# Eight slots for tokens and weights of routed rows, and another order behind the last attention tile

## The chip, the cores and the metric

The kernel runs on one core of a Trainium2 chip. Its time is the device time of one execution in microseconds (us); lower is better. The engines are TensorE (PE, with its weight loads as PEld), VectorE (DVE), ScalarE (ACT), GpSimd (POOL) and SyncE (SP, which here only issues DMAs). Each runs its own list of instructions in order, and they meet in semaphores.

## The reference

The input is x of 2 x 2048 tokens by 256 numbers. The kernel computes one transformer block:

```python
x = x + attention(layernorm(x), Wq, Wk, Wv, Wo)   # linear attention, 16 heads, rope, elu+1
x = x + ffn(layernorm(x), norm_scale, w_router, w_up, w_down)

def ffn(x):                       # 8 experts, the best 2 of each token
    xn = rms_norm(x)
    scores, idx = top_k(xn @ w_router.T, 2)
    weights = softmax(scores)
    u, gate = split(moe_linear(xn, idx, w_up))    # [M, 256] -> 2 x [M, 512]
    down = moe_linear(u * silu(gate), idx, w_down)  # -> [M, 256]
    return sum(down * weights) + x
```

## The kernel before

**First stage: attention and routing.** 4096 tokens make 32 tiles of 128. `over_tiles` walks steps n = -3 to 34, and in each step every engine works on several tiles at once: the projections of tile n+2, the attention of tile n, the residual and router scores of tile n-1 (DVE `residual`, `top_values`, `variances`), the second norm of tile n-2 (ACT `second_norm`, which writes the normed row into `rows` and the new residual into `acc`), the softmax weights of a group of tiles (ACT `gap_exp`, DVE `weights_of`), the token numbers (POOL `token_columns`), and the scatter of each token's row into the regions of its two experts (POOL `scatter`, two indirect DMAs a tile, into the DRAM buffer `routed_rows`). Groups have 4 tiles, then 2, and the last four tiles are groups of their own. The order in each step is written out by hand. For the last two tiles (`last_steps`) ACT does the second norm after the evacuations of q. Behind the last tile DVE counts the rows per expert and builds tables (`take_counts`, `tile_counts`, `tile_tables`, `spread_tables`) that say for each tile of routed rows where it starts and which expert it has; SP and ACT store zero rows behind each region (`store_pads`, four each).

**Second stage: routed rows.** 71 tiles of 128 routed rows are processed: 28 pairs of tiles with one expert (56 tiles), and 15 singles. `over_routed` walks all engines through the pair steps (the middle ones in a hardware loop of 4 pairs a turn) and the single steps. Step t of the pairs, by engine:

- SP `load_pair`: loads the 2 x 128 rows of a pair into two of the four slots of `xr` (`rot_parts` in the profile). For pair t it waits until DVE has done the row weights of pair t-2 (`w_step`), as these read the same slots.
- PE `pair_up(t, 0)` (24 matmuls, L1774: gate, then up product of the first half of the hidden numbers), `pair_transposes(t+1)` (L1758), `pair_up(t, 1)` (24), `pair_down(t-1)` (24, L1740). Each float32 operand is split into a high and a low float16 part, so each product is three matmuls.
- ACT: silu of a gate (L734), high parts (L740, L748).
- DVE: `pair_hidden` (L1287: up times silu; `hid`, called attn in the profile), the low parts `pair_rows_low` (L1280) and `pair_hidden_low` (L1292), `row_weights` of the two tiles (L1266, L1268, L1270: is the tile's expert this row's first; copy of the token number into `token_of`; the weight into `w_row`), and `weigh` (L1275: down product times weight, into `y`, also called attn).
- POOL `add_rows` (L1455): an indirect DMA that adds a tile's 128 rows of `y` to the output rows that `token_of` names. Two tiles of a pair have no token in common and are added at once; everything else is added one after the other: before a pair's additions POOL waits until those of the pair before have landed (`added`), and in the singles before each addition for the one before.

`y`, `token_of` and `w_row` have four slots each (RING), a pair takes two. A DMA of an addition reads `y` and `token_of` until it lands, so DVE waits in `row_weights` for `added` before it overwrites `token_of`:

```python
def row_weights(at0, n, u, landed):
    if not (isinstance(landed, int) and landed < 1):
        dve.wait_ge(added[u % 2], 16 * landed)
```

In a pair step `landed` is t-1: all pairs up to t-2. This wait stands between the first half and the second half of DVE's step. In a single step the order is the same: weights, then product, then `weigh` of the single before.

Of the kernel before, what the change touches and what calls it, by code (L numbers as in the profile page):

```python
# [5 lines left out]
P = 128  # L6
# [13 lines left out]
XRING = 8  # L20
PIECE = 512
# [31 lines left out]
def block_kernel(nc, x, x_t, w_qk, w_v, w_o, w_o_rows, norm_scale_col, rope, norm_scale, w_router, w_up, w_down, consts_f, consts_b,  # L53
# [12 lines left out]
    assert paired <= HALF and singles <= HALF and paired % RING == 0  # L66
# [4 lines left out]
    with ExitStack() as ctx:  # L71
# [144 lines left out]
        w_row = sb("w_row", [P, RING, 1])  # L216
        token_of = sb("token_of", [P, RING, 1], U32)
# [210 lines left out]
        def over_routed(eng, pair_step, single_step):  # L428
# [3 lines left out]
            for t in range(-1, body):  # L432
                pair_step(t, t % 2)
            with eng.Fori(1, whole) as group:
                for k in range(body):
                    pair_step(group * body + k, k % 2)
            for t in range(whole * body, pairs):
                pair_step(t, t % 2)
            single_step(-1, RING - 1)
            pair_step(pairs, pairs % 2)  # L440
            for t in range(singles + 1):
                single_step(t, t % RING)
# [102 lines left out]
        def _(act):  # L545
# [67 lines left out]
            def second_norm(n):  # L613

                b, u, at3 = (n + 1) % 2, n % XRING, (n + 4) % XRING
                act.wait_ge(shift_ready, 2 * n + 2)
                if n >= XRING:
                    act.wait_ge(scattered[u], 32 * (n // XRING))
                if n >= RING:
                    act.wait_ge(acc_stored[n % RING], 16 * (n // RING))  # L620
                nc.scalar.activation(rows[:, u, 0:dim], xin[:, u, 0:dim], ACT.Identity,
                                     bias=shift[:, b, 1:2], scale=inv3[:, at3, 2:3]).then_inc(xn_ready, 1)
# [59 lines left out]
            def step(n):  # L682
# [22 lines left out]
                if alive(n - 2) and last_steps:  # L705
                    second_norm(n - 2)
                if group_ended(n - 2) is not None and last_steps:
                    gap_exp(group_ended(n - 2))
                if alive(n):
# [33 lines left out]
            def pair_step(t, b):  # L743
# [11 lines left out]
            def single_step(t, u):  # L755
# [21 lines left out]
        def _(dve):  # L777
# [384 lines left out]
            def step(n):  # L1162
# [32 lines left out]
                if ended2 is not None:  # L1195
# [17 lines left out]
                if n > -3 and n < tiles + 1:  # L1213
                    variances(n)
                if alive(n + 1):
# [43 lines left out]
            def row_weights(at0, n, u, landed):  # L1259
# [8 lines left out]
                nc.vector.tensor_copy(token_of[:, u, :], xr[:, u, TOKEN:TOKEN + 1].bitcast(U32)).then_inc(w_step, 1)  # L1268
                dve.wait_ge(w_step, 3 * n + 2)
                nc.vector.scalar_tensor_tensor(w_row[:, u, :], is_first[:, u % 2:u % 2 + 1], xr[:, u, W_GAP:W_GAP + 1],  # L1270
                                               xr[:, u, W_SECOND:W_SECOND + 1], ALU.mult, ALU.add).then_inc(w_step, 1)

            def weigh(n, u):
                dve.wait_ge(w_step, 3 * n + 3)
                nc.vector.tensor_scalar(y[:, u, :], ps_down[u % 2][:, 0:dim], w_row[:, u, :], y_unscale[:, :],  # L1275
# [20 lines left out]
            def pair_step(t, b):  # L1296
                if alive_pair(t):
                    pair_hidden(t, b, 0)
# [580 lines left out]
```

## Time and profile before

| | |
|---|---|
| median of 3 runs | 717.88 us (715.96 to 718.94) |
| the profiled execution | 716.17 us, its span 714.0 us |
| mean granted clock of TensorE | 0.974 |
| PE matmuls busy | 623.5 us (87%) |
| DVE busy | 465.9 us (65%) |
| ACT busy | 371.6 us (52%) |
| POOL busy | 332.7 us (47%) |
| additions (L1455) | 71 issues, 1559 ns mean |

The span runs from the first to the last instruction, the execution's own time has 2.17 us more around it. The first stage ends near 350 us, the pairs run from 356 to 630 us, the singles to the end. A number in brackets behind an instruction is the time for which its engine stood idle before it, and what ended that.

### The profile page before, as it was taken

Reading aid. Unit: us, or ns where it says so; the run is one execution under the profiler, and the core shown is the slowest. Engines: PE = TensorE matmul, PEld = TensorE weight load, DVE = VectorE, ACT = ScalarE, POOL = GpSimd, SP = SyncE. Lnnn points to the kernel's source line nnn. Section 1 sums busy time; section 2 is a strip of 40 time slices with the busy share of each in tenths; the row PEclk is TensorE's granted clock in tenths of the full one; section 3 lists DMA queues with packets and bytes.
Section 4 is the critical chain, followed back from the end, with each engine's and each line's share of the span. In section 5 each row is a group of like instructions: output and inputs, shape, how many; then the busy total and the mean of one; then the engine's idle time right before and its main releaser. Section 6 shows DMA issues by size and latency. Waiting matters only on the chain.

```text
span 714.0 us, 17509 instructions
## 1 busy us (share of the span) xinstructions
PE 623.5 (87%) x5204; PEld 457.9 (64%) x5205; DVE 465.9 (65%) x1434; ACT 371.6 (52%) x777; POOL 332.7 (47%) x331
## 2 busy tenths in 40 slices
PE   5999999999889898988189999899899989789992
PEld 3666666666656565655168777777777778656661
DVE  4766667888999999995445555555555555455651
ACT  1699887788877877775233333233333323223330
POOL 2544666767668766765403332233333233343332
PEclk9999999999999999999689999999999999999997
DMA  6755522212222122011403333333333333333321
GB/s 210 303 187 179 205 75 75 75 47 74 69 76 90 57 73 68 31 39 61 149 16 62 56 58 53 59 54 49 59 54 57 53 60 59 55 54 59 60 39 22
DMA packets 42835, 56.79 MB, mean 80 GB/s; under 512 B 5489, under 2 KB 38129, under 8 KB 41745
## 3 DMA queue, kind: packets, MB, share of 16 engines
q0 software_dynamic: 13344, 17.97, 14.7%
q1 hardware_dynamic: 24880, 23.51, 11.8%
q10 hardware_dynamic: 4544, 14.48, 5.6%
q8 instruction: 36, 0.59, 0.3%
q14 instruction: 31, 0.25, 0.1%
HBM read 32.59 MB, written 23.35 MB: 78 GB/s over the span
## 4 chain that ended last, share of the span: by engine, by line
DMA 20%; issue 15%; DVE 13%; PE 9%; ACT 4%; POOL 4%; DVEq 1%; ACTq 1%; POOLq 0%; SPq 0%
DMA out<-attn,token_of 19%; DVE attn L1287 3%; POOL out L1455 2%; ACT phi L740 2%; PE bank L1720 2%; DVE attn L1275 2%; PE bank L1740 2%; PE bank L1774 1%; POOL routed_rows L1408 1%; PE bank L1488 1%; DMA rot_parts<-routed_rows 1%; DVE rows L985 1%; PE bank L1483 1%; PE bank L1585 1%; PE bank L1562 1%
## 5 line engine op out<-in xcount | busy, mean ns | idle before, releaser
L1455 POOL DMA_INDIRECT out<-attn,token_of x71 | 110.7, 1559 | 247.5 <-DVE attn L1275 201.4
L1774 PE MATMUL bank<-v_pad,up_sb 128*128 128x256 f16 x1344 | 158.1, 275 | 1.6 <-DVE v_pad L1280 1.5
L1774 PEld LDWEIGHTS bank<-v_pad,up_sb 128*128 x1344 | 132.0, 99 | 19.2 <-issue 2.9
L740 ACT ACTIVATE phi<-attn 128x512 f16<-128x512 f32 x56 | 35.0, 626 | 106.4 <-DVE attn L1287 106.4
L673 ACT ACTIVATE attn<-bank 128x512 f32<-128x512 f32 x128 | 66.1, 603 | 38.0 <-PE bank L1562 38.0
L1740 PE MATMUL bank<-down_sb,phi 128*128 x448 | 80.0, 279 | 4.4 <-DVE attn L1275 4.4
L1408 POOL DMA_INDIRECT routed_rows<-rows,slot_of x64 | 71.2, 1113 | 17.2 <-issue 15.3
L1488 PE MATMUL bank<-wqk_sb,xT 128*128 128x512 f32 x128 | 63.1, 616 | 2.0 <-DVE rot_parts L871 1.4
L1740 PE MATMUL bank<-down_small,xT 128*128 x224 | 62.1, 277 | 0.0
L1344 POOL TENSOR_TENSOR rot<-rot_parts 128x512 f32<-128x512 f32 x32 | 40.5, 1267 | 32.7 <-DVE rot_parts L871 31.4
L1740 PEld LDWEIGHTS bank<-down_sb,phi 128*128 128x128 f16 x448 | 43.8, 98 | 16.3 <-issue 5.2
L1292 DVE SCALAR_TENSOR_TENSOR xT<-phi,attn 128x512 f16<-128x512 f16 x56 | 38.5, 687 | 20.2 <-ACT phi L740 20.2
L1266 DVE TENSOR_TENSOR is_first<-rot_parts,state 128x1 f32<-128x1 f32 x71 | 11.2, 158 | 60.1 <-DMA out<-attn,token_of 56.6
L748 ACT ACTIVATE v_pad<-bank 128x512 f16<-128x512 f32 x28 | 16.7, 597 | 61.0 <-PE bank L1758 61.0
L1287 DVE SCALAR_TENSOR_TENSOR attn<-bank,hid_scale,q_work 128x512 f32<-128x512 f32 x56 | 41.9, 748 | 9.9 <-PE bank L1774 9.8
L734 ACT ACTIVATE q_work<-bank,unscale 128x512 f32<-128x512 f32 x56 | 38.4, 686 | 18.7 <-PE bank L1774 17.9
L1361 POOL TENSOR_TENSOR kacc<-kacc,phi 128x256 f32<-128x256 f32 x30 | 21.9, 731 | 52.7 <-PE bank L1586 52.7
L1280 DVE SCALAR_TENSOR_TENSOR v_pad<-bank,v_pad 128x512 f16<-128x512 f32 x28 | 19.4, 691 | 40.2 <-ACT v_pad L748 40.2
L1275 DVE TENSOR_SCALAR attn<-bank,w_row,y_unscale 128x256 f32<-128x256 f32 x71 | 36.1, 539 | 13.3 <-PE bank L1740 13.2
L1488 PE MATMUL bank<-wv_sb,xT 128*128 128x264 f32 x128 | 35.4, 400 | 9.8 <-DVE rank_prod L995 9.8
L1562 PE MATMUL bank<-q_work,kT 32*128 32x256 f32 x512 | 36.7, 400 | 7.6 <-ACT q_work L658 7.5
L1488 PEld LDWEIGHTS bank<-wv_sb,xT 128*128 128x128 f32 x128 | 24.1, 194 | 29.4 <-issue 27.2
(187 smaller groups left out, 1337.2 us busy)
## 6 DMA issues: line engine op xcount, KB each, us to landing
up_sb<-w_up ACTq DMA_DIRECT2D x8, 1024.0 KB, 5.2
rot_parts<-routed_rows SPq DMA_DIRECT2D x28, 260.0 KB, 2.8
xin<-x SPq DMA_DIRECT2D x32, 128.0 KB, 2.3
xT<-x_t SPq DMA_DIRECT2D x32, 128.0 KB, 3.1
down_sb<-w_down ACTq DMA_DIRECT2D x8, 512.0 KB, 6.9
out<-acc SPq DMA_DIRECT2D x32, 128.0 KB, 2.3
rot_parts<-routed_rows SPq DMA_DIRECT2D x15, 130.0 KB, 2.2
out<-attn,token_of POOLq DMA_INDIRECT x71, 3.8
```

Source lines behind the costliest of these rows:

```text
L673: nc.scalar.activation(attn[:, g, :, :], ps_scores[g][:, :], ACT.Relu).then_inc(attn_cut, 1)
L740: nc.scalar.activation(pair_hT_high[:, b, h, :, :], hid[:, h, :], ACT.Copy, scale=1 / LOW_SHIFT).then_inc(pair_hT_high_ready, 1)
L1275: nc.vector.tensor_scalar(y[:, u, :], ps_down[u % 2][:, 0:dim], w_row[:, u, :], y_unscale[:, :], ALU.mult, ALU.mult).then_inc(y_ready, 1)
L1287: nc.vector.scalar_tensor_tensor(hid[:, h, :], bank[2 * h + 1][:, :], hid_scale[:, :], sgate, ALU.mult, ALU.mult).then_inc(pair_hid_ready, 1)
L1292: nc.vector.scalar_tensor_tensor(pair_hT_low[:, b, h, :, :], pair_hT_high[:, b, h, :, :], -LOW_SHIFT, hid[:, h, :].rearrange("p (c t) -> p ...
L1344: nc.gpsimd.tensor_tensor(rot[:, :], rot_a[:, :], rot_b[:, :], ALU.add).then_inc(rot_ready, 1)
L1408: pool.indirect_dma_start(out=routed_rows[:, :], out_offset=bass.IndirectOffsetOnAxis(ap=slot_of[:, u, k:k + 1], axis=0), in_=rows[:, u, : ...
L1455: pool.indirect_dma_start(out=out[:, :], out_offset=bass.IndirectOffsetOnAxis(ap=token_of[:, u, :], axis=0), in_=y[:, u, :], in_offset=Non ...
L1488: last = nc.tensor.matmul(dst, lhs(c), rhs(c), start=c == 0, stop=c == chunks - 1)
L1562: last = nc.tensor.matmul(ps_scores[g][:, c * dim:(c + 1) * dim], kT[rows32, c, :], q_pair[rows32, c, :, :], start=False, stop=True, skip_ ...
L1740: last = nc.tensor.matmul(dst, hidden_T, w, start=c == 0 and k == 0, stop=c == HC - 1 and k == 2)
L1774: last = nc.tensor.matmul(dst[:, q * 2 * P:(q + 1) * 2 * P], w[:, part * PIECE + n0:part * PIECE + n0 + P], rows_T[:, b, c, :], start=c == ...
```

## The change

`token_of` and `w_row` get eight slots (WRING), so that a pair's slots come round every fourth pair; `over_routed` passes the slot position modulo 4 (pairs) and 8 (singles). `row_weights` goes to the head of DVE's pair step and waits for additions up to pair t-4 (`landed` t-3). `y` keeps four slots, and the wait that guards it is now in `weigh`. In the singles, `row_weights` keeps its place with a later slot to wait for, and `weigh` waits for the addition four tiles back.

In the first stage: ACT's `second_norm` is split into `normed_rows` and `residual_rows`, and in the last steps `gap_exp` goes between the two; the wait for the store of `acc` is now in front of `residual_rows` alone. DVE's `weights_of` in step n = tiles (32) goes from before the residual of the last tile to behind `variances`. POOL's `token_columns` comes one step earlier and waits for the scatters that read these slots of `rows` before, instead of for `rows` itself.

```diff
 XRING = 8
+WRING = 8
 PIECE = 512
...
     assert experts == 8 and hidden == 512
-    assert paired <= HALF and singles <= HALF and paired % RING == 0
+    assert paired <= HALF and singles <= HALF and paired % WRING == 0
     table_width = HALF + singles
...
         is_first = sb("is_first", [P, 2])
-        w_row = sb("w_row", [P, RING, 1])
-        token_of = sb("token_of", [P, RING, 1], U32)
+        w_row = sb("w_row", [P, WRING, 1])
+        token_of = sb("token_of", [P, WRING, 1], U32)
...
             for t in range(-1, body):
-                pair_step(t, t % 2)
+                pair_step(t, t % 4)
             with eng.Fori(1, whole) as group:
                 for k in range(body):
-                    pair_step(group * body + k, k % 2)
+                    pair_step(group * body + k, k)
             for t in range(whole * body, pairs):
-                pair_step(t, t % 2)
-            single_step(-1, RING - 1)
-            pair_step(pairs, pairs % 2)
+                pair_step(t, t % 4)
+            single_step(-1, WRING - 1)
+            pair_step(pairs, pairs % 4)
             for t in range(singles + 1):
-                single_step(t, t % RING)
+                single_step(t, t % WRING)
...
+                normed_rows(n)
+                residual_rows(n)
+
+            def normed_rows(n):
+
                 b, u, at3 = (n + 1) % 2, n % XRING, (n + 4) % XRING
...
                     act.wait_ge(scattered[u], 32 * (n // XRING))
+                nc.scalar.activation(rows[:, u, 0:dim], xin[:, u, 0:dim], ACT.Identity,
+                                     bias=shift[:, b, 1:2], scale=inv3[:, at3, 2:3]).then_inc(xn_ready, 1)
+
+            def residual_rows(n):
+                b, u = (n + 1) % 2, n % XRING
                 if n >= RING:
                     act.wait_ge(acc_stored[n % RING], 16 * (n // RING))
-                nc.scalar.activation(rows[:, u, 0:dim], xin[:, u, 0:dim], ACT.Identity,
-                                     bias=shift[:, b, 1:2], scale=inv3[:, at3, 2:3]).then_inc(xn_ready, 1)
                 nc.scalar.activation(acc[:, n % RING, :], xin[:, u, 0:dim], ACT.Identity,
...
                 if alive(n - 2) and last_steps:
-                    second_norm(n - 2)
+                    normed_rows(n - 2)
                 if group_ended(n - 2) is not None and last_steps:
                     gap_exp(group_ended(n - 2))
+                if alive(n - 2) and last_steps:
+                    residual_rows(n - 2)
                 if alive(n):
...
-            def pair_step(t, b):
+            def pair_step(t, q):
+                b = q % 2
                 if alive_pair(t):
...
-            def single_step(t, u):
+            def single_step(t, w):
+                u = w % RING
                 b = u % 2
...
                     table_edges()
-                if ended2 is not None:
+                if ended2 is not None and n != tiles:
                     weights_of(ended2)
...
                     variances(n)
+                if n == tiles:
+                    weights_of(ended2)
                 if alive(n + 1):
...
-            def row_weights(at0, n, u, landed):
+            def row_weights(at0, n, u, w, landed):
...
                                         ALU.is_equal).then_inc(w_step, 1)
-                nc.vector.tensor_copy(token_of[:, u, :], xr[:, u, TOKEN:TOKEN + 1].bitcast(U32)).then_inc(w_step, 1)
+                nc.vector.tensor_copy(token_of[:, w, :], xr[:, u, TOKEN:TOKEN + 1].bitcast(U32)).then_inc(w_step, 1)
                 dve.wait_ge(w_step, 3 * n + 2)
-                nc.vector.scalar_tensor_tensor(w_row[:, u, :], is_first[:, u % 2:u % 2 + 1], xr[:, u, W_GAP:W_GAP + 1],
+                nc.vector.scalar_tensor_tensor(w_row[:, w, :], is_first[:, u % 2:u % 2 + 1], xr[:, u, W_GAP:W_GAP + 1],
                                                xr[:, u, W_SECOND:W_SECOND + 1], ALU.mult, ALU.add).then_inc(w_step, 1)
-            def weigh(n, u):
+            def weigh(n, u, w, landed):
                 dve.wait_ge(w_step, 3 * n + 3)
-                nc.vector.tensor_scalar(y[:, u, :], ps_down[u % 2][:, 0:dim], w_row[:, u, :], y_unscale[:, :],
+                if not (isinstance(landed, int) and landed < 1):
+                    dve.wait_ge(added[u % 2], 16 * landed)
+                nc.vector.tensor_scalar(y[:, u, :], ps_down[u % 2][:, 0:dim], w_row[:, w, :], y_unscale[:, :],
                                         ALU.mult, ALU.mult).then_inc(y_ready, 1)
...
-            def pair_step(t, b):
+            def pair_step(t, q):
+                b = q % 2
                 if alive_pair(t):
+                    dve.wait_ge(pair_loaded[b], 8 * (t - b) + 16)
+                    for i in range(2):
+                        row_weights(2 * t + i, 2 * t + i, 2 * b + i, 2 * q + i, t - 3)
                     pair_hidden(t, b, 0)
...
                     pair_hidden_low(t, b, 0)
-                    dve.wait_ge(pair_loaded[b], 8 * (t - b) + 16)
-                    for i in range(2):
-                        row_weights(2 * t + i, 2 * t + i, 2 * b + i, t - 1)
                     pair_hidden(t, b, 1)
...
                         dve.wait_ge(pair_down_psum, 2 * (t - 1) + i + 1)
-                        weigh(2 * (t - 1) + i, 2 * (1 - b) + i)
-
-            def single_step(t, u):
+                        weigh(2 * (t - 1) + i, 2 * (1 - b) + i, 2 * ((q + 3) % 4) + i, t - 2)
+
+            def single_step(t, w):
+                u = w % RING
                 if alive_single(t + 1):
...
                     dve.wait_ge(rows_loaded[u], 4 * (t - u) + 16)
-                    row_weights(single_column(t), paired + t, u, pairs + t // 2 - 1)
+                    row_weights(single_column(t), paired + t, u, w, pairs + t // 2 - 3)
                     hidden_product(t, u)
...
                     dve.wait_ge(down_psum, t)
-                    weigh(paired + t - 1, (u + 3) % RING)
+                    weigh(paired + t - 1, (u + 3) % RING, (w + 7) % WRING, pairs + (t - 1) // 2 - 1)
...
                 s, first = group_slots(g), group_starts[g]
-                pool.wait_ge(xn_ready, first + group_sizes[g])
+                for m in range(first, first + group_sizes[g]):
+                    if m >= XRING:
+                        pool.wait_ge(scattered[m % XRING], 32 * (m // XRING))
                 nc.gpsimd.tensor_copy(rows[:, s, TOKEN:TOKEN + 1].bitcast(U32),
...
                     rotated(n + 2)
-                if ended2 is not None:
-                    token_columns(ended2)
+                if group_ended(n - 1) is not None:
+                    token_columns(group_ended(n - 1))
                 if alive(n + 1) and alive(n + 3):
...
-            def add_rows(n, u):
+            def add_rows(n, u, w):
                 pool.wait_ge(y_ready, n + 1)
...
                 pool.indirect_dma_start(
-                    out=out[:, :], out_offset=bass.IndirectOffsetOnAxis(ap=token_of[:, u, :], axis=0),
+                    out=out[:, :], out_offset=bass.IndirectOffsetOnAxis(ap=token_of[:, w, :], axis=0),
                     in_=y[:, u, :], in_offset=None, compute_op=ALU.add).then_inc(added[u % 2], 16)
-            def pair_step(t, b):
+            def pair_step(t, q):
+                b = q % 2
                 if alive_pair(t - 1):
...
-                        add_rows(2 * (t - 1) + i, 2 * (1 - b) + i)
-
-            def single_step(t, u):
+                        add_rows(2 * (t - 1) + i, 2 * (1 - b) + i, 2 * ((q + 3) % 4) + i)
+
+            def single_step(t, w):
+                u = w % RING
                 if alive_single(t - 1):
...
                     pool.wait_ge(added[1], 16 * (pairs + (t - 1) // 2))
-                    add_rows(paired + t - 1, (u + 3) % RING)
+                    add_rows(paired + t - 1, (u + 3) % RING, (w + 7) % WRING)
...
-            def pair_step(t, b):
+            def pair_step(t, q):
+                b = q % 2
                 e = expert_of(2 * t) if alive_pair(t) else None
...
-            def single_step(t, u):
+            def single_step(t, w):
+                u = w % RING
                 e = expert_of(single_column(t)) if alive_single(t) else None
```

## Rows read from the trace of the kernel before

**Rows 1.** The chain that ended last, by line (page, part 4: share of the span).

```profile
DMA out<-attn,token_of 19%; DVE attn L1287 3%; POOL out L1455 2%; ACT phi L740 2%; PE bank L1720 2%; DVE attn L1275 2%; PE bank L1740 2%; PE bank L1774 1%; POOL routed_rows L1408 1%; PE bank L1488 1%; DMA rot_parts<-routed_rows 1%; DVE rows L985 1%; PE bank L1483 1%; PE bank L1585 1%; PE bank L1562 1%
```

**Rows 2.** The waits of PE, 384 to 622 us: total us, times, longest us.

```profile
PE bank L1758 <- DMA rot_parts<-routed_rows: 19.9, 22, 1.9
```

**Rows 3.** Timeline, 440 to 461 us: start us, us, engine, line, names [idle before].

```profile
449.98 0.16 DVE L1266 TENSOR_TENSOR is_first<-rot_parts,state 128x1 f32<-128x1 f32 x1 [1.41 <-DMA out<-attn,token_of]
...
450.24 0.22 DVE L1270 SCALAR_TENSOR_TENSOR w_row<-is_first,rot_parts 128x1 f32<-128x1 f32 x1
...
452.46 0.99 DVE L1275 TENSOR_SCALAR attn<-bank,w_row,y_unscale 128x256 f32<-128x256 f32 x2
...
454.15 0.66 PE L1758 MATMUL bank<-cf,rot_parts 128*128 128x128 f32 x4 [0.95 <-DMA rot_parts<-routed_rows]
...
454.64 2.78 PE L1774 MATMUL bank<-v_pad,up_sb 128*128 128x256 f16 x24
...
459.95 1.26 PE L1774 MATMUL bank<-v_pad,up_sb 128*128 128x256 f16 x10
```

**Rows 4.** Timeline of PE, pairs 1 to 3 and 27; 373.81 is of the chain.

```profile
370.53 0.66 PE L1758 MATMUL bank<-cf,rot_parts 128*128 128x128 f32 x4 [1.15 <-DMA rot_parts<-routed_rows]
...
373.81 2.69 PE bank L1740 x24
...
376.32 2.78 PE L1774 MATMUL bank<-v_pad,up_sb 128*128 128x256 f16 x24
...
379.37 2.79 PE L1774 MATMUL bank<-v_pad,up_sb 128*128 128x256 f16 x24
...
384.61 2.78 PE L1774 MATMUL bank<-v_pad,up_sb 128*128 128x256 f16 x24
...
387.82 2.78 PE L1774 MATMUL bank<-v_pad,up_sb 128*128 128x256 f16 x24
...
613.45 5.40 PE L1774 MATMUL bank<-v_pad,up_sb 128*128 128x256 f16 x48
```

**Rows 5.** Timeline from the last pair to the end (transition and additions).

```profile
626.11 0.52 PE L1740 MATMUL bank<-down_sb,phi 128*128 x2 [4.41 <-DVE attn L1275]
...
630.41 0.38 PE L1483 MATMUL bank<-cf,rot_parts 128*128 128x128 f32 x2
...
633.20 1.55 POOL L1455 DMA_INDIRECT out<-attn,token_of  x1 [3.01 <-DMA out<-attn,token_of]
...
635.05 1.55 POOL L1455 DMA_INDIRECT out<-attn,token_of  x1 [0.30 <-issue]
...
640.22 1.55 POOL L1455 DMA_INDIRECT out<-attn,token_of  x1 [3.61 <-DVE attn L1275]
...
640.78 0.15 DVE L1268 COPY token_of<-rot_parts 128x1 uint32<-128x1 uint32 x1
...
705.90 1.55 POOL L1455 DMA_INDIRECT out<-attn,token_of  x1 [3.00 <-DMA out<-attn,token_of]
```

**Rows 6.** Busy time by stretch, 620 to 630 us: PEclk is the granted clock.

```profile
620.00:630.00 10.00, 5.59 (x37) 4.15 (x35) 4.03 (x12) 0.90 (x2) 3.52 (x3) 0.83 0.38 60
```

**Rows 7.** Timeline behind the last attention tile, 338 to 350 us.

```profile
338.84 1.16 PE L1488 MATMUL bank<-wo_sb,yT 128*128 128x264 f32 x4 [0.36 <-ACT yT L611]
...
340.27 0.16 DVE L981 RECIPROCAL w_first<-gap 128x1 f32<-128x1 f32 x1 [0.87 <-ACT gap L650]
...
340.84 0.42 DVE L922 TENSOR_TENSOR xin<-bank,xin 128x264 f32<-128x264 f32 x1
...
345.92 3.97 ACTq L461 DMA_DIRECT2D routed_rows<-pad_rows  x4
```

**Rows 8.** The chain that ended last, around the first load.

```profile
349.55 2.75 DMA routed_rows<-pad_rows
...
353.11 2.69 DMA rot_parts<-routed_rows
```

**Rows 9.** Line L1455, the additions: time from issue to landing.

```profile
DMA to landing us min/median/max: 3.6/3.8/4.5
```


## The prediction

> **What bounds the kernel now.** I read the chain that ended last first. Its largest item by far is the transfer that adds weighted rows into the output, DMA out<-attn,token_of [rows 1]: from 377 us on the chain goes round a loop of POOL issue, that transfer and one DVE product, 9.5 us each time. TensorE (PE) is called 87% busy, so the loop must be costing it something, and the waits of PE between 384 and 622 us say where: it stands only before the transposes of the next pair (L1758), for the load of routed rows [rows 2].
>
> The timeline of one pair gives the loop [rows 3]. DVE starts the row weights (L1266) at 449.98, after 1.41 us of waiting for an addition to land; the wait guards `token_of` and `w_row`, four slots, against the additions of the pair two before, which still read them. The last row weight ends at 450.24 + 0.22 = 450.46. Only then may SP load the pair after next into the same buffer (`load_pair` waits for `w_step`). The rows arrive 3.7 us later: PE's transposes start at 454.15, after 0.95 us of standing. Behind the row weights DVE does the second hidden product, the second low part and the two weighings (452.46 to 453.45), which release the next two additions, and so round again. The loop holds the pace, and PE pays through a late load.
>
> I take the period from PE [rows 3, 4]. The first half of pair 3 starts at 384.61, that of pair 27 at 613.45: 24 periods in 228.84 us, 9.535 us each.
>
> **The change part by part.** Every product, transfer and row stays; what changes is order and slots.
>
> (a) Pairs. Row weights move to the head of DVE's step and wait for additions of the pair four before instead of two before. Their slots are eight deep. The wait that guards `y` (four slots) is now in `weigh`, on the pair two before. With additions lasting 1.85 us from first to second issue [rows 5], 3.8 us to land [rows 9] and some 0.7 us to the next issue (the last ten singles' additions, (705.90 - 659.75) / 10 = 4.62 apart, leave 0.8 beside the landing), a pair's additions are over 6.4 us after they begin. The new wait looks back two periods, so I price it at nothing. If that cover went, what stands behind it on DVE is the two weighings, the row weights and so the loads.
>
> Row weights of pair t now follow directly on the weighings of pair t-2. PE's step starts at S. DVE gets the last down product about 0.3 us after S, weighs 0.5 us, does two row weights in 1.0 us, and is done at about S+1.9. The first hidden product has its operand at S+2.9 (24 matmuls and 0.3 us), so the moved instructions cost nothing, and 1 us is spare. SP's load then arrives at S+1.9+3.7 = S+5.6. It is needed at S + a period + 2.7, some 11 us. The load leaves the path with over 5 us to spare.
>
> What is late next? Following each engine through a step, ACT and DVE finish the second low part at about S+8.1, and PE uses it one half and one transpose into the down products of the next step. POOL needs 6.4 us of each period. DVE is busy 5.2 of 9.5. So PE's own work is next. Its parts without the wait: from the first to the second half with transposes between, 379.37 - 376.32 = 3.05 and 387.82 - 384.61 = 3.21; from the second half to the next step 5.24 (379.37 to 384.61), 5.31 (454.64 to 459.95), on average 5.43 over the 24 periods [rows 3, 4]. Ends: 3.05 + 5.24 = 8.29, which pair 2 achieved as a whole, and 3.21 + 5.73 (the longest) with a little rest, 8.70. I take 3.15 + 5.40 = 8.55, nearest to the average. Gain 24 x (9.535 - 8.55) = 23.6 us, with ends 24 x 0.83 = 19.9 (also the total of PE's wait in [rows 2]) and 24 x 1.245 = 29.9.
>
> (b) First periods. The transposes of pair 2 waited 1.15 us for their load [rows 4]; the load of pair 2 waits for the row weights of pair 0, now about 7 us earlier. Gain 1.15, ends 0 and 1.4.
>
> (c) From pairs to singles. PE stood 4.41 us before the down products of pair 27, and then ran them from 626.11 to 630.41, 4.30 us, where the same 24 took 2.69 in pair 0 [rows 4, 5]. The granted clock of 620 to 630 us is 0.83 of full speed [rows 6], a mixture of the two levels, 1.2 and 2.4 GHz: after it had stood, PE ran at the low one. So the standing cost 1.6 us of slow clock too. Here DVE was late by additions again. In the new order the low part is ready 2.5 us after the last up product, under 2.9 us of down products and transposes of PE. PE saves 4.41 + 1.6, less 0.3 for what may remain: 5.7 us.
>
> But the end of the kernel hangs on POOL's additions. In singles each waits for the one before. Pair 27's additions must now wait for those of pair 26, as they follow after 2.9 us of PE instead of over 8: first addition of pair 26 at about 9.0 us after the start of step 27, its second landed at 14.65, pair 27's at 15.4 and 17.25, landed at 21.05, and the first single's addition at 21.8. Before, it began at 640.22 - 613.45 = 26.8. That is 5.0 us saved. The 14 further additions took 65.7 us (640.22 to 705.90), 4.69 each, first paced by PE, then by landing; paced by landing alone as the last ten they take 4.62, 64.6 in all. So 6.0 us for (c), with ends 3.5 (the singles stay at 4.69 and 1.5 us of standing remains) and 7.5 (the lowest steps of the chain).
>
> (d) Behind the last attention tile. At 340.27 DVE started the weights of tile 30's group after 0.87 us of waiting for ACT, and the residual of tile 31 stood behind them until 340.84, although PE's projection had ended at 340.00 [rows 7]. With the weights behind the variances the residual can start 0.28 us after PE: 0.56 us saved. POOL's roots and DVE's shifts follow at once, so they pass this on. In the two steps before, ACT's exponential of the gap goes ahead of the 0.5 us residual activation, which gives DVE up to 0.5 us, of which the ACT-bound attention matmuls swallow a part. Behind this, ACT's four padding stores start at 345.92, the last is what the chain waits for, and it gates SP's first load [rows 7, 8]. ACT's own amount of work ahead of the stores is the same. The later `weights_of` holds up only table counts that come 0.8 us later. POOL's token columns, one step earlier, wait for scatters issued three or more steps of about 10 us back: no cost; in mid-phase POOL had slack there. I take 0.9 us, with ends -0.3 and 1.5.
>
> **A rule that speaks against it.** In the singles a DVE copy at 640.78 ran inside a POOL issue that began at 640.22, and the issue still took 1.55 us, the usual time [rows 5]. In pairs the copies of `token_of` lay behind both issues; in the new order they fall into them. The Trainium skill, "SBUF — State Buffer", section "Who interferes with whom", says that a DVE copy in a two-port mode and GpSimd take a shared pair of ports from each other for a whole instruction, so that a DMA issued by GpSimd can stall for its descriptors. The trace does not agree at this size. By that rule two copies of 0.15 us would lengthen POOL's 6.4 us to 6.7 at most, still under the period; the sum stays.
>
> **Sum.** 23.6 + 1.15 + 6.0 + 0.9 = 31.65 us. The span goes from 714.0 to 682.4, the profiled execution from 716.17 (2.17 around the span) to 684.5. The median shown, 717.88, is 1.7 above that execution, so a median compared with it is 686.2; I say 686. The ends add to 23.1 (19.9 + 0 + 3.5 - 0.3) and 40.3: 695 and 678.
>
> **The rivals.**
> Floor reached (C): PE gets pair 2's 8.29 us throughout. For it: that period had no wait. Against: no later second half reached 5.24. Gain 29.9 + 8.05 = 38, time 680.
> A new wait on DVE (B): the moved row weights or late weighings keep the first hidden product or PE's down products waiting half of what was saved. For it: DVE's slack there is about 1 us by my count, and each step has ten cross-engine releases. Against: DVE idles 4 us of a period. Period 9.05: 11.6 + 8.05 = 20, time 698.
> The load stays late (D): the change doesn't do what it says, because something else than the row weights releases it. For it only that the wait is named by inference; against: the 3.7 us fit in every pair. Gain some 6 us from (c) and (d), 712.
> Slower (E): loads that ran before the additions now run inside them (S+1.9 to S+5.6 against S+1.0 to S+6.7), and additions take longer to land. POOL's loop becomes the pace when landing exceeds 8.55 - 1.85 - 0.7 = 6.0 us, and the kernel slower than before from 7.3. Landing doubled to 7.6 gives 10.15 a period: 24 x 0.615 = 14.8 lost, 8.05 gained, time 725. Against: in singles loads and additions overlap already, and of 71 additions none took over 4.5 us [rows 9]. The Trainium skill, "DMA: Bandwidth & Descriptors", section "Issuing engines are not separate DMA queues", says that both kinds interleave on the same 16 DMA engines, which is why such a rival exists.
>
> **How the numbers follow.** Forecast 0.62, C 0.12, B 0.16, D 0.04, E 0.05, 0.01 left. My range of 679 to 699 holds the forecast's own range, C and B. A measurement of this kernel tells 0.5%, 3.6 us, from no change. Faster by more than that: the forecast, B, C and D, 0.94, of which I take 0.01 off for D, near the bound: 0.93; within it 0.02; slower 0.05.
>
> **What would show it.** After: no PE wait at L1758 from pair 2 on, no DVE wait for additions at L1266; periods between first halves of 8.4 to 8.7 us; no standing before the last pair's down products; the first single's addition 21 to 22 us after the start of pair 27; singles paced by landings, 4.6 us each; SP's first load 0.5 to 1.4 us earlier. I am wrong if PE waits for DVE in the pairs (B), or POOL's additions land after over 6 us (E), or if PE's second halves stretch beyond 5.5 us without a named wait.

## The result and the profile after

The changed kernel takes 678.4 us (677.35 to 678.9, 4 runs) beside 718.41 us of the kernel before (715.96 to 720.26): a ratio of 0.9443, 95% interval 0.9411 to 0.9475, 40 us faster. I had predicted 686 and a range of 679 to 699, so the time is just outside it, on the fast side; the terms of my own sum had a lower end of 678, which the range had left out. The profiled execution took 678.9 us with a span of 677.0, 37.0 us less than the span before.

The page of the changed kernel (span; busy time; two groups with busy time, mean and idle time before them) shows the same work, closer packed:

```profile
span 677.0 us, 17533 instructions
...
PE 611.2 (90%) x5204; PEld 461.9 (68%) x5205; DVE 469.2 (69%) x1434; ACT 371.8 (55%) x777; POOL 332.5 (49%) x331
...
L1476 POOL DMA_INDIRECT out<-attn,token_of x71 | 110.6, 1557 | 212.7 <-DVE attn L1292 157.0
...
L1304 DVE SCALAR_TENSOR_TENSOR attn<-bank,hid_scale,q_work 128x512 f32<-128x512 f32 x56 | 42.1, 751 | 51.5 <-PE bank L1797 51.5
```

PE is busy 90% of a shorter span, and the POOL additions (now L1476) are no longer what DVE waits for. The waits between 370 and 590 us (total, times, longest) hold no line of PE:

```profile
POOL out L1476 <- DVE attn L1292: 153.8, 27, 27.4
...
ACT q_work L745 <- PE bank L1797: 70.3, 51, 2.5
...
DVE attn L1304 <- PE bank L1797: 46.1, 53, 1.3
...
DVE attn L1292 <- DMA out<-attn,token_of: 0.2, 1, 0.2
```

Everybody waits for PE: ACT and DVE for its products, POOL for DVE's weighings. The row on additions that stood on DVE's path before [rows 3] is down to one wait of 0.2 us.

The timeline of one pair of the changed kernel:

```profile
439.51 0.54 DVE L1292 TENSOR_SCALAR attn<-bank,w_row,y_unscale 128x256 f32<-128x256 f32 x1
...
439.88 2.78 PE L1797 MATMUL bank<-v_pad,up_sb 128*128 128x256 f16 x24
...
440.82 1.56 POOL L1476 DMA_INDIRECT out<-attn,token_of  x1 [4.87 <-DVE attn L1292]
...
441.22 0.15 DVE L1283 COPY token_of<-rot_parts 128x1 uint32<-128x1 uint32 x1
...
441.40 0.22 DVE L1285 SCALAR_TENSOR_TENSOR w_row<-is_first,rot_parts 128x1 f32<-128x1 f32 x1
...
442.50 0.60 PE L1781 MATMUL bank<-cf,rot_parts 128*128 128x128 f32 x4
...
446.54 0.63 ACT L751 ACTIVATE phi<-attn 128x512 f16<-128x512 f32 x1 [1.41 <-DVE attn L1304]
...
447.20 0.69 DVE L1309 SCALAR_TENSOR_TENSOR xT<-phi,attn 128x512 f16<-128x512 f16 x1 [0.70 <-ACT phi L751]
...
447.81 0.54 DVE L1292 TENSOR_SCALAR attn<-bank,w_row,y_unscale 128x256 f32<-128x256 f32 x1
...
448.17 2.78 PE L1797 MATMUL bank<-v_pad,up_sb 128*128 128x256 f16 x24
```

The row weights (L1283, L1285) end at 441.62, 1.7 us after PE's first half began at 439.88; I had said 1.9. The transposes at 442.50 follow the first half without standing (0.95 us in [rows 3]). The second high part (ACT, 446.54), its low part (447.20) and the first weighing (447.81) come before PE's next step at 448.17. There is also a copy of `token_of` at 441.22 inside the POOL issue that began at 440.82; that issue took 1.56 us, the usual time. The rule of the Trainium skill, "SBUF — State Buffer", section "Who interferes with whom", by which the two could block each other, does not show in copies of 0.15 us.

The timeline of PE gives the periods, and the passage to the singles:

```profile
373.50 2.78 PE L1797 MATMUL bank<-v_pad,up_sb 128*128 128x256 f16 x24
...
376.56 2.78 PE L1797 MATMUL bank<-v_pad,up_sb 128*128 128x256 f16 x24
...
381.80 2.78 PE L1797 MATMUL bank<-v_pad,up_sb 128*128 128x256 f16 x24
...
384.86 2.78 PE L1797 MATMUL bank<-v_pad,up_sb 128*128 128x256 f16 x24
...
580.92 5.40 PE L1797 MATMUL bank<-v_pad,up_sb 128*128 128x256 f16 x48
...
589.37 0.40 PE L1763 MATMUL bank<-down_sb,phi 128*128 x2 [0.21 <-issue]
...
592.22 0.38 PE L1506 MATMUL bank<-cf,rot_parts 128*128 128x128 f32 x2
```

First halves of pairs 2 and 3 start at 373.50 and 381.80, and that of pair 27 at 580.92. These last 24 periods are 8.297 us each, all of them 3.05 or 3.06 from the first half to the second and 5.24 on to the next first half (below, "the stretch": the second half and the 24 down products). Before it was 9.535 [rows 4]. The down products of the last pair start at 589.37 after 0.21 us of standing (4.41 before [rows 5]) and end at 592.22. PE ran at full speed there: the granted clock was 1.00 from 589.37 to 592.22 and the 24 products took 2.85 us, where before it was 0.60 from 626.1 to 630.4 and they took 4.30.

POOL's additions from the last pairs to the end, by its timeline:

```profile
591.74 1.56 POOL L1476 DMA_INDIRECT out<-attn,token_of  x1 [0.30 <-DVE attn L1292]
...
596.33 1.56 POOL L1476 DMA_INDIRECT out<-attn,token_of  x1 [3.03 <-DMA out<-attn,token_of]
...
603.36 1.56 POOL L1476 DMA_INDIRECT out<-attn,token_of  x1 [3.61 <-DMA out<-attn,token_of]
...
668.86 1.56 POOL L1476 DMA_INDIRECT out<-attn,token_of  x1 [2.94 <-DMA out<-attn,token_of]
```

The time from issue to landing of all 71:

```profile
DMA to landing us min/median/max: 3.7/3.9/5.8
```

And the end of the first stage:

```profile
337.96 1.16 PE L1511 MATMUL bank<-wo_sb,yT 128*128 128x264 f32 x4 [0.37 <-ACT yT L612]
...
339.15 0.43 DVE L935 TENSOR_TENSOR xin<-bank,xin 128x264 f32<-128x264 f32 x1 [0.79 <-PE bank L1511]
...
340.72 0.15 DVE L994 RECIPROCAL w_first<-gap 128x1 f32<-128x1 f32 x1
...
343.81 3.75 ACTq L462 DMA_DIRECT2D routed_rows<-pad_rows  x4
...
354.05 1.08 PE L1781 MATMUL bank<-cf,rot_parts 128*128 128x128 f32 x4 [5.57 <-DMA rot_parts<-routed_rows]
```

The first transposes of routed rows in the kernel before:

```profile
355.94 1.09 PE L1758 MATMUL bank<-cf,rot_parts 128*128 128x128 f32 x4 [6.19 <-DMA rot_parts<-routed_rows]
```

The residual of tile 31 (L935) now starts at 339.15, when PE's projection has just ended (337.96 + 1.16), the weights of tile 30 (L994) after it; ACT's padding stores start 2.1 us and the first transposes of routed rows 1.89 us earlier than before [rows 7].

So the 37.0 us between the spans are: 1.89 to the first transposes (part of it a matter of clock, as run 4 shows), 0.92 more to the start of pair 3 (384.61 to 381.80 is 2.81 in all), 24 x 1.238 = 29.7 in the periods, and 4.5 from there to the last addition (705.90 - 613.45 = 92.45 before, 668.86 - 580.92 = 87.94 after). What the medians differ by beyond 37 comes nearly all from which executions were profiled: the profiled one before (716.17) lay 2.2 us below its median, the one after 0.5 above.

### The profile page after: what moved, and what is told of

Read it like the earlier page. It is cut to its first block and busy times, and to the rows that moved or that the text cites. A ratio compares the mean times of both kernels' runs of the same rounds, so it can differ in the third digit from the quotient of the medians.

```text
span 677.0 us, 17533 instructions
## 1 busy us (share of the span) xinstructions
PE 611.2 (90%) x5204; PEld 461.9 (68%) x5205; DVE 469.2 (69%) x1434; ACT 371.8 (55%) x777; POOL 332.5 (49%) x331
## 5 line engine op out<-in xcount | busy, mean ns | idle before, releaser
L1476 POOL DMA_INDIRECT out<-attn,token_of x71 | 110.6, 1557 | 212.7 <-DVE attn L1292 157.0
L1763 PE MATMUL bank<-down_sb,phi 128*128 x448 | 75.1, 273 | 0.2 <-issue 0.2
L1292 DVE TENSOR_SCALAR attn<-bank,w_row,y_unscale 128x256 f32<-128x256 f32 x71 | 38.5, 543 | 15.6 <-PE bank L1763 15.2
L1511 PEld LDWEIGHTS bank<-wv_sb,xT 128*128 128x128 f32 x128 | 23.6, 190 | 29.5 <-issue 27.4
L1743 PE MATMUL bank<-up_sb,q_work 128*128 x180 | 41.3, 379 | 0.0
L1585 PEld LDWEIGHTS bank<-q_work,kT 32*128 32x128 f32 x512 | 23.1, 184 | 20.4 <-ACT q_work L667 13.5
```

The source lines that it names most:

```text
L1476: pool.indirect_dma_start(out=out[:, :], out_offset=bass.IndirectOffsetOnAxis(ap=token_of[:, w, :], axis=0), in_=y[:, u, :], in_offset=Non ...
L1511: last = nc.tensor.matmul(dst, lhs(c), rhs(c), start=c == 0, stop=c == chunks - 1)
L1585: last = nc.tensor.matmul(ps_scores[g][:, c * dim:(c + 1) * dim], kT[rows32, c, :], q_pair[rows32, c, :, :], start=False, stop=True, skip_ ...
L1743: last = nc.tensor.matmul(dst[b][:, :], rows_T[:, b, c, :], w[:, part * PIECE:(part + 1) * PIECE], start=k == 0, stop=k == len(products) - 1)
L1763: last = nc.tensor.matmul(dst, hidden_T, w, start=c == 0 and k == 0, stop=c == HC - 1 and k == 2)
```

## The experiments

**1. The second stage alone.** The first stage is put back: `second_norm` whole, `weights_of` ahead of the residual, `token_columns` a step later.

```diff
-                if ended2 is not None and n != tiles:
+                if ended2 is not None:
                     weights_of(ended2)
```

> The changed second stage (eight slots, row weights at the head of DVE's step) with the first stage as it was before. Theory: the gain is that of the pairs and their neighbours, and the first stage's new orders are worth 2.5 us by the two traces (first transposes of routed rows 1.89 us earlier, although the step before the last tiles began 0.57 us later). So 678.4 + 2.5 = 681, with periods of 8.30 us between first halves as in the changed kernel. Rival: the first stage's orders do nothing beyond noise, 678.5. Second rival: the 6 us by which the pairs ran faster than forecast come from how the first stage ends (clock, alignment): then the periods here would be 8.4 to 8.7 us and the time 684 to 690.

Measured: 678.86 us, ratio to before 0.9457 (0.9438 to 0.9476). The periods are 8.297 us. So the speed of the pairs does not come from how the first stage ends; the second stage is the gain. The first rival has it in the time: 678.9 is 0.5 us above the whole change (1.0 us by the two ratios to the kernel before), not 2.5, and the intervals overlap. The start of pair 3 came 1.8 us later than in the whole change, but the 14 additions of the singles took 64.3 us here and 65.5 there.

**2. Slots without the new place.** As run 1, but the row weights stay between the halves.

```diff
                 if alive_pair(t):
-                    dve.wait_ge(pair_loaded[b], 8 * (t - b) + 16)
-                    for i in range(2):
-                        row_weights(2 * t + i, 2 * t + i, 2 * b + i, 2 * q + i, t - 3)
                     pair_hidden(t, b, 0)
...
                     pair_hidden_low(t, b, 0)
+                    dve.wait_ge(pair_loaded[b], 8 * (t - b) + 16)
+                    for i in range(2):
+                        row_weights(2 * t + i, 2 * t + i, 2 * b + i, 2 * q + i, t - 3)
                     pair_hidden(t, b, 1)
```

> As the run before, but the row weights stay in their old place between the two halves of DVE's step; only the eight slots and their later wait are new. Theory: the wait for additions was all that mattered. Without it DVE reaches the row weights at about 5.4 us after PE's step begins, ends them at 6.4, and the load lands at 10.1, under the 10.9 at which PE needs it: period 8.30 us, time 681 as the run before. Rival: the place matters as well; the load comes 0.3 to 0.8 us too late, PE stands again at its transposes, and the period is 8.6 to 9.1: 689 to 703.

Measured: 680.49 us, ratio 0.9479 (0.9459 to 0.9498). The mean period is 8.33 us. The waits of PE in this kernel, 370 to 590 us:

```profile
PE bank L1776 <- DMA rot_parts<-routed_rows: 0.3, 1, 0.3
```

It stood once in 25 periods. The slots and their wait are nearly all of the gain; the head of the step gives a margin, worth 1.6 us between the medians of runs 1 and 2. In the trace of run 2 PE stood 1.00 us before the transposes of pair 2 (1.15 before, none in run 1), and there is one late load in mid-stage, the line above.

**3. The new place without the slots.** The first stage is as in run 1, and the singles have their old wait too.

```diff
-                        row_weights(2 * t + i, 2 * t + i, 2 * b + i, 2 * q + i, t - 3)
+                        row_weights(2 * t + i, 2 * t + i, 2 * b + i, 2 * q + i, t - 1)
```

> Row weights at the head of DVE's step, but with the wait of four slots (all additions up to the pair two before must have landed). Theory: the order needs the slots. At the head the additions of the pair two before have just been released by the weighings, so DVE stands for 5.7 us there, and the loop is landing, row weights, then all of DVE's step (5.3 us) and the weighings: a period of about 12.5 us, time near 790. Rival: the order alone gives part of the gain, period under 9.5 us, time under 718.

Measured: 771.33 us in one run, with a mean period of 11.71 us and a mean granted clock of 0.951 (0.974 before). The waits, 384 to 622 us:

```profile
DVE is_first L1278 <- DMA out<-attn,token_of: 108.1, 39, 4.9
...
PE bank L1792 <- DVE v_pad L1294: 52.0, 21, 3.8
```

The order needs the slots: DVE stands for the landing at the head of its step, and PE now for DVE. The period was less than the 12.5 I expected; the direction and the place were right.

**4. The first stage alone.** The second stage has the old place and the old wait (`landed` t-1 in the pairs, and in the singles as here).

```diff
-                    row_weights(single_column(t), paired + t, u, w, pairs + t // 2 - 3)
+                    row_weights(single_column(t), paired + t, u, w, pairs + t // 2 - 1)
```

> The new orders of the first stage with the second stage's waits and order as before. Theory: 2.5 us of 718.4, so 716, ratio 0.9965; the transposes of the first routed rows begin 1.9 to 2.5 us earlier against the same point of step 30. Rival: what the first stage gives is swallowed because the loop through additions sets the pairs' pace: no, the loop starts later by as much as the loads do, so a ratio of 1.000 would speak for the stores or the table being gated by something that does not move.

Measured over 12 runs: 716.03 us against 717.34, ratio 0.998 (0.9969 to 0.9991). That is 1.3 us (0.6 to 2.2), more than nothing and less than the 2.5 read off one pair of traces. From the state product of tile 30 (attention) to the first transposes of routed rows the five traces with the old first stage took 37.8, 37.5, 36.2, 37.5 and 37.6 us (before, runs 1 to 3 and 7), the four with the new one 35.3, 36.8, 36.6 and 37.0 (after, runs 4 to 6). The means differ by 0.9; the one pair of traces overstated it. The granted clock shows why. These are 318 to 328 us, by engine, with the clock as the third number from the end, first before and then after:

```profile
318.00:328.00 10.00, 7.91 (x75) 5.68 (x73) 5.91 (x24) 5.57 (x16) 5.15 (x7) 0.83 0.09 30
...
318.00:328.00 10.00, 7.43 (x80) 5.52 (x79) 7.18 (x32) 6.91 (x19) 5.21 (x7) 1.00 0.09 31
```

In the kernel before TensorE ran at its lower level for about a third of these 10 us (0.83 of full speed), after not at all. Of the nine traces seven have 0.83 here, of either first stage; only those of the changed kernel and of run 2 have 1.00. Among the seven the old first stage took 37.5 to 37.8 us and the new one 36.6 to 37.0; among the other two 36.2 (old) and 35.3 (new). So at equal clock the new orders are worth 0.8 to 0.9 us, and the other 1.5 us or so of the 2.5 go with the clock. What decides which execution has it stays open. Which of the three edits gives the 0.8 to 0.9 was not tried.

**5. Late loads without a wait for additions.** The changed kernel with the row weights behind the second low part.

```diff
                     pair_hidden_low(t, b, 1)
+                    dve.wait_ge(pair_loaded[b], 8 * (t - b) + 16)
+                    for i in range(2):
+                        row_weights(2 * t + i, 2 * t + i, 2 * b + i, 2 * q + i, t - 3)
```

> The changed kernel with the row weights moved to behind the second low part of DVE's step (eight slots and their wait kept), so that the next loads are late again, now without any wait for additions. Theory: after PE has stood before the transposes its sequencer has lost its lead, and the down products behind them, whose weight addresses are worked out from a register, come a little late: the stretch from second half to next first half is 5.4 to 5.5 us again as in the kernel before (5.43), not 5.24 as in the changed one. The loop is load 3.7, transposes 0.4, second half 2.6, hidden product, high and low part 2.4, row weights 1.0, period about 10.2 us, time about 725. Rival: the stretch of 5.43 came from the wait for additions itself (transfers landing while the down products run), then it stays at 5.24 here.

Measured: 724.61 us, ratio 1.0115 (1.0064 to 1.0166); the mean period is 9.96 us. The stretch is 5.43 us on average again. The timeline of PE in this kernel:

```profile
451.66 0.66 PE L1781 MATMUL bank<-cf,rot_parts 128*128 128x128 f32 x4 [1.02 <-DMA rot_parts<-routed_rows]
...
454.77 0.39 PE L1763 MATMUL bank<-down_sb,phi 128*128 x2
...
455.12 0.40 PE L1763 MATMUL bank<-down_sb,phi 128*128 x2
...
455.51 0.40 PE L1763 MATMUL bank<-down_sb,phi 128*128 x2
...
455.88 0.41 PE L1763 MATMUL bank<-down_sb,phi 128*128 x2
...
456.25 0.38 PE L1763 MATMUL bank<-down_sb,phi 128*128 x2
```

After the stand at 451.66 the down products of the first four weight blocks start 0.35 to 0.39 us apart (454.77 to 455.12, 455.51, 455.88, 456.25); in the changed kernel each block of three products takes 0.33. The late loads alone bring the longer stretch back, with no addition in the way.

PE's sequencer works out the weight addresses by register operations (FUSED_REGOPS on the line of the down products) before the weight loads that use them. For one pair of the changed kernel, 443 to 448.1 us, the operations and the loads (ns min/median/max, first and last start):

```profile
L1763 PEldq FUSED_REGOPS  x10: 46/46/60, 444.5 to 445.9; - x10
...
L1763 PEld LDWEIGHTS bank<-down_sb,phi x16: 97/98/98, 445.4 to 447.8; 128*128 128x128 f16 x16
```

and the operations of the pair above in run 5:

```profile
L1763 PEldq FUSED_REGOPS  x10: 46/46/60, 454.6 to 456.0; - x10
```

In the changed kernel the first operation starts about 1 us ahead of the first load (0.7 to 1.1 us in the pairs between 380 and 600 us). Here it is at 454.6 with the first product at 454.77 already (0.11 to 0.13 us ahead of the first load in every pair, and as little in the kernel before behind each stand): the sequencer has no lead left, and the first blocks go at its pace, until its last operation at 456.0.

**6. The same with down weights at a fixed address.** All pairs use the down weights of expert 0, so PE neither reads the expert number nor works out addresses for them; the output is another one.

```diff
-                e = expert_of(2 * t)
+                e = 0
```

> As the run before, but the down products of the pairs take expert 0's weights at a fixed address, so that PE reads no expert number and works out no address for them (this changes the result; the products are as many and as large). Theory of the sequencer: the stretch from second half to next first half falls to 5.24 us though PE still stands about 2 us in each period; the period stays, as the loop through load and row weights doesn't hold the down products. Rival: clock or memory effects of the standing make the products late; then the stretch stays at 5.4 to 5.5.

Measured: 724.75 us, ratio 1.0117 (1.0049 to 1.0185), mean period 9.91 us.

```profile
453.97 0.66 PE L1782 MATMUL bank<-cf,rot_parts 128*128 128x128 f32 x4 [1.31 <-DMA rot_parts<-routed_rows]
...
454.46 2.78 PE L1798 MATMUL bank<-v_pad,up_sb 128*128 128x256 f16 x24
...
457.08 0.38 PE L1764 MATMUL bank<-down_sb,phi 128*128 128x256 f16 x2
...
457.41 0.38 PE L1764 MATMUL bank<-down_sb,phi 128*128 128x256 f16 x2
...
457.74 0.38 PE L1764 MATMUL bank<-down_sb,phi 128*128 128x256 f16 x2
...
458.06 0.38 PE L1764 MATMUL bank<-down_sb,phi 128*128 128x256 f16 x2
...
458.39 0.38 PE L1764 MATMUL bank<-down_sb,phi 128*128 128x256 f16 x2
```

The stand is longer (1.31 us at 453.97, 1.02 in run 5), the down products come 0.33 us apart at once (457.08, 457.41, 457.74, 458.06, 458.39), and every stretch from pair 2 on is 5.24 us. The granted clock was 1.00 from 380 to 620 us in this run and in run 5. So it is neither the clock nor the traffic but the register work of the sequencer; reading the expert number and working out the addresses were taken away together, so their parts are not told apart.

**7. The kernel before with down weights at a fixed address.** The edit is that of run 6, made to the kernel before.

> The kernel before with the pairs' down products at a fixed address (expert 0's weights; this changes the result). Theory of the sequencer: the stretch from second half to next first half is 5.24 us instead of 5.43, while the period stays at 9.5 us, since the loop through the additions sets it: only the standing grows by 0.2 us. Rival: the stretch is PE's own work with that traffic, and stays at 5.43.

Measured: 718.45 us, ratio 1.0013 (0.9993 to 1.0033), mean period 9.56 us. Every stretch from pair 1 on is 5.24 us, and the part from first to second half, which holds the stand, is 4.32 on average instead of 4.11. The wait of PE, 384 to 622 us (19.9 us before [rows 2]):

```profile
PE bank L1759 <- DMA rot_parts<-routed_rows: 25.3, 23, 1.8
```

The register operations on the line of the down products, first in the kernel before:

```profile
L1740 PEldq FUSED_REGOPS  x430: 46/46/60, 373.4 to 702.1; - x144
```

and in this one:

```profile
L1741 PEldq FUSED_REGOPS  x150: 46/46/60, 637.4 to 703.0; - x150
```

The pairs' ones are gone (what is left is of the singles). What I had read as PE's own pace held 0.19 us a period of late starts behind the stand. In the kernel before they cost no time: without them the stand is longer by about as much (0.21), as the loop through the additions sets the period.

## Why the prediction was wrong in size

**The loop and what frees it: right.** Additions, row weights, load, transposes; no PE wait at L1758's place, no DVE wait for additions. Run 3 and run 2 show that the slots are what opens it. The moved row weights cost nothing, the new wait in `weigh` at most its one 0.2 us, and POOL kept up (4.9 us idle ahead of the pair's additions at 440.82 in the trace after).

**The term of the pairs: mis-sized, and this is the step that failed.** I took 8.55 us for the period, out of 3.15 from half to half and 5.40 to the next, "nearest to the average" of 5.43. The period is 8.297. The average was taken in steps where PE had just stood, and it is not a property of PE's work: runs 5 to 7 show that it comes with the stand and goes with the register operations. That is 0.16 us of the 0.25 by which the period was too long. The other 0.09 is in the 3.15: the 3.21 in it is from pair 3, whose transposes began 2.72 us after the first half against 2.62 in the changed kernel, and the part is 3.06. Pair 2, the one period without any stand, had shown 8.29, and I made it the rival "floor reached" with a chance of 0.12. The term was 23.6 us; measured 29.7, within its stated ends (19.9 to 29.9), at the far one. This error is 6.1 us.

**First periods:** 1.15 forecast, 0.92 measured between the first transposes and pair 3.

**From pairs to singles: 6.0 forecast, 4.5 measured.** The stand fell from 4.41 to 0.21 and PE's down products end 11.3 us after pair 27's start. The first single's addition came at 22.4 us (21.8 worked out): those of pair 27 began as worked out, at 15.4 and 17.3 us, but the second of them took 4.43 us to land instead of 3.8. And the 14 further additions took 65.5 us, not 64.6: landing paces 12 of them by name now (the other two waits of POOL are as long, 3.61 and 2.91 us), and their sum was 63.9 to 66.5 us in the traces of before, after and runs 1 to 5 and 7. I had priced them by the last ten of one trace.

**First stage:** 0.9 forecast, 1.3 (0.6 to 2.2) measured by run 4, 1.9 in the one trace, 0.8 to 0.9 between traces of equal clock. The size was right; what the one trace has above it is the granted clock, of which the prediction had no term.

**From span to median:** I took the 1.7 us by which the profiled execution lay below its median over to the new kernel. The changed kernel's median is 0.5 us below its profiled one. That makes 2.2 us more. With the right terms alone the forecast would have been 717.88 - 37.0 = 680.9, inside the range; both errors together carried the time below it. The ends of the terms added up to 678, so the range of 679 to 699 did not hold all of the forecast's own, as the prediction says it does. The terms sum to 31.65 against 37.0 between spans: 6.1 and about 1 in the first stage too little, 1.7 in the other two too much. Of the rivals, C is what happened; its own sum still came out at 680. B, D and E did not: additions landed in 3.7 to 5.8 us where E needed 7.3. The longest did grow, from 4.5 to 5.8, and as the loads now overlap the additions in the pairs, E's mechanism is not refuted, only its size. Of the signs with a figure four missed: the periods (8.30 us, named 8.4 to 8.7), the first single's addition (22.4, named 21 to 22), the singles (4.68 each, named 4.6) and SP's first load (1.8 earlier, named 0.5 to 1.4).

## What to carry to other kernels

Where a stage is paced by a loop through a transfer, look for the one period that ran without the wait, and take the bottleneck's pace from that, not from the mean of its parts in periods that had the wait. A buffer of a few bytes (here token numbers and weights) can hold a whole loop of 9.5 us; giving it more slots was enough, the new place was a margin. What a move at a stage's end is worth should not be read from one pair of traces when like traces differ by over 1 us; compare traces with the same granted clock in that stage.

## What the runs showed of the hardware

After PE has stood, products whose weight addresses come from a register start late: the first weight blocks of three products come 0.35 to 0.39 us apart instead of 0.33, in all 0.19 us per period of 72 products, and with fixed addresses the effect is gone though PE stands longer. The traces show the sequencer 0.7 to 1.1 us ahead of the down products' first weight load while PE is fed, and 0.11 to 0.13 us ahead behind a stand. What makes the landings of additions in the singles differ, 63.9 to 66.5 us for the same 14 steps, stays open.

The granted clock can differ between executions in the same place: 0.83 of full speed between 318 and 328 us in seven of nine traces and 1.00 in two, and with the same code the seven took 1.3 to 1.5 us longer over the end of the first stage.
